# A later count in one wait of ScalarE: the first attended copy of each pair of heads waits for the output products of its own step

## The edit

The count that ScalarE's copy of the attended values waits for, in step j = 0 of a pair, goes from 8g - 8 to 8g - 4; in the steps j = 1, 2 and 3 it stays. In the first pair the step j = 0 has no such copy.

```diff
@@ -1204,7 +1204,7 @@
                 for j in range(4):
                     n = 4 * g + j
                     if not (is_first(g) and j == 0):
-                        attended_hi(n - 1, 8 * g - 4 + (4 if j == 3 else -4 if j == 0 else 0), prev(j))
+                        attended_hi(n - 1, 8 * g - 4 + (4 if j == 3 else -4 if j == 0 else 0) + (0 if j else 4), prev(j))
                     if not (last and j >= 2):
                         k_hi(n + 2, *after(g, j, 2))
                         if due(n - j % 2):
```

## What the kernel has to compute

```python
x = _rmsnorm(hidden_states, ln_weight)
h_q = (x @ w_q.T).reshape(b, lq, H, DH)
h_k = (key_value_states @ w_k.T).reshape(b, lk, H, DH)
h_v = (key_value_states @ w_v.T).reshape(b, lk, H, DH)
score = jnp.einsum('bqhd,bkhd->bhqk', h_q, h_k)
score = score + position_bias[None]
score = jnp.where(m, score, -jnp.inf)
score = jax.nn.softmax(score, axis=-1)
score = jnp.where(m, score, 0.0)
attn = jnp.einsum('bhqk,bkhd->bqhd', score, h_v).reshape(b, lq, H * DH)
out = attn @ w_out.T
return hidden_states + out
```

## Where the time went without the edit

| | |
|---|---|
| median of 3 runs | 1033.08 us (1032.78 to 1035.7) |
| time of the profiled execution | 1033.08 us |
| its span in the profile | 1031.3 us |
| mean granted TensorE clock | 0.988 |
| TensorE (PE) busy | 994.4 us, 96% |
| VectorE (DVE) busy | 808.1 us, 78% |
| ScalarE (ACT) busy | 520.3 us, 50% |
| GpSimd (POOL) busy | 554.9 us, 54% |

### Its profile

The page is one execution under the profiler, slowest core; times in us unless marked ns, Lnnn a source line. Parts: engine busy times, 40 slices in busy tenths (PEclk is TensorE's granted clock), DMA queues, the critical chain, the costliest instruction groups (busy, mean ns, idle before and its releaser), DMA issues.

```text
span 1031.3 us, 18059 instructions
## 1 busy us (share of the span) xinstructions
PE 994.4 (96%) x5664; PEld 863.2 (84%) x5664; DVE 808.1 (78%) x1389; ACT 520.3 (50%) x1279; POOL 554.9 (54%) x507
## 2 busy tenths in 40 slices
PE   8999999999999978999999999999999998899995
PEld 7887888799999967888888888888888887678784
DVE  6868776665566469999999999999999999663616
ACT  7744444432222236666666666666656565353261
POOL 0345775653454348665676666676566675262204
PEclk9999999999999989999999999999999998999998
DMA  7543444354443363333334233333223331100011
GB/s 265 181 147 122 169 169 155 132 215 168 160 164 143 124 223 109 92 102 107 104 104 127 86 97 99 122 104 118 96 87 104 126 123 44 53 21 1 1 41 41
DMA packets 57585, 119.81 MB, mean 116 GB/s; under 512 B 7232, under 2 KB 11328, under 8 KB 57536
## 3 DMA queue, kind: packets, MB, share of 16 engines
q1 hardware_dynamic: 57536, 119.19, 34.3%
HBM read 83.51 MB, written 35.65 MB: 116 GB/s over the span
## 4 chain that ended last, share of the span: by engine, by line
PE 64%; DVE 9%; issue 4%; POOL 2%; ACT 1%; DVEq 0%; POOLq 0%; ACTq 0%
PE psum L1772 18%; PE psum L1774 17%; PE psum L1773 17%; PE psum L1778 7%; PE psum L1779 3%; PE psum L1934 2%; DVE nmax L1433 1%; DVE acc L1457 1%; DVE smx L1429 1%; DVE nmax L1431 1%; DVE smx L1427 1%; DVE rest L1450 1%; DVE esum L1440 0%; DVE pt L1336 0%; DVE mix L1336 0%
## 5 line engine op out<-in xcount | busy, mean ns | idle before, releaser
L1772 PE MATMUL psum<-mix,av_hi 128*128 128x256 f32 (+1 forms) x512 | 179.4, 350 | 3.5 <-POOL mix L694 1.9
L694 POOL TENSOR_TENSOR mix<-kf,mix 128x512 fp32r<-128x512 f32 x64 | 83.3, 1301 | 164.8 <-ACT mix L924 164.8
L1772 PEld LDWEIGHTS psum<-mix,av_hi 128*128 128x128 f32 x512 | 97.9, 191 | 12.0 <-POOL mix L694 2.1
L1772 PE MATMUL psum<-xn_lo,ext_hi 128*128 128x512 f32 x256 | 104.5, 408 | 0.0
L1774 PE MATMUL psum<-mix,av_hi 128*128 128x512 f32 x256 | 101.5, 396 | 0.0
L1136 ACT ACTIVATE smx<-smx,nmax 128x128 f32<-128x128 f32 x256 | 99.1, 392 | 4.3 <-DVE nmax L1433 4.3
L1773 PE MATMUL psum<-mix,av_lo 128*128 128x512 f32 x256 | 101.0, 395 | 0.0
L1774 PE MATMUL psum<-xn_hi,ext_hi 128*128 128x512 f32 x256 | 100.8, 394 | 0.0
L1773 PE MATMUL psum<-xn_hi,ext_lo 128*128 128x512 f32 x256 | 100.4, 392 | 0.0
L924 ACT ACTIVATE mix<-psum 128x512 fp32r<-128x512 f32 x76 | 45.6, 599 | 100.4 <-PE psum L1774 97.6
L1457 DVE TENSOR_TENSOR acc<-psum,acc 128x512 f32<-128x512 f32 x128 | 87.0, 680 | 3.0 <-PE psum L1774 3.0
(11 more groups left out here) (251 smaller groups left out, 3199.7 us busy)
## 6 DMA issues: line engine op xcount, KB each, us to landing
kf<-k_blocks SPq DMA_DIRECT2D x64, 256.0 KB, 2.7
wvq_hi<-v_blocks SPq DMA_DIRECT2D x64, 256.0 KB, 2.9
raw<-in_wk SPq DMA_DIRECT2D x16, 512.0 KB, 3.6
k_blocks<-far SPq DMA_DIRECT2D x32, 256.0 KB, 2.3
raw<-in_wv SPq DMA_DIRECT2D x16, 512.0 KB, 4.4
v_blocks<-rows SPq DMA_DIRECT2D x32, 256.0 KB, 2.2
raw<-in_wq SPq DMA_DIRECT2D x16, 512.0 KB, 3.2
raw<-in_wo SPq DMA_DIRECT2D x16, 512.0 KB, 3.3
```

The costliest lines, as they stand in the source:

```text
L694: g.tensor_tensor(dst_lo, src, dst_hi, ALU.subtract).then_inc(s_lo, 1)
L1772: mm(out, lhs(0), rhs(1), start=first, stop=False)
```

## Forecast, written ahead of the run

TensorE, busy 50.00 of 50 us in the attention stage, was taken to bound the kernel, with VectorE at 48.61. The sum was 1033 + 54 (wait) + 21 (clock) = 1108 us, range 1084 to 1128.

## Timing with the edit

Change in run time: +9.3%.

The changed kernel takes 1131.37 us (median of 4 runs, 1126.65 to 1131.85) against 1033.38 us before: ratio 1.0934, 95% interval 1.09 to 1.0967. It is slower, as forecast, but by 98 us and not by 75, and so above the range.

The account below looks back on a forecast made before the run.

Parts of the forecast that it names:

- The wait: First step of a pair: TensorE's attended products begin at 639.2, not 635.61; 3.6 us in 15 of 16 pairs, 54 us.
- What the higher count asks for: ScalarE's copy of attended values, first step: 8g-4 instead of 8g-8 adds the two output products of the same step.
- VectorE: After the delayed copies in a pair's first step: late by some 4.2 us, about 0.6 in hand, adds little.
- The clock: TensorE after each new gap: at most 2.5 us lost to a lower clock, estimated 1.4 on average, 21 us in all.
- The rival in which the copy's wait is met early: TensorE runs far enough ahead, five copies fit before the attended products; time stays 1033 us; within 0.3% given 0.02.

## Review

### Why the prediction was wrong: the wait was sized right, the clock at half its price

**The cause.** The changed count makes ScalarE's copy of the attended values wait for output products that TensorE runs in the same step. The copies behind it in ScalarE's order include the probabilities that TensorE's next product needs. So TensorE stands idle 3.50 us in 15 of 16 pairs (3.42 in the last), and the clock falls to half each time. Of the 98 us that the change costs, 15 x 3.67 = 55 are the wait and 15 x 2.69 = 40 the clock; nearly 3 more arose in the first pair, which the change does not touch. With the gap filled by 14 matmuls whose results nobody reads, the wait stayed, the clock stayed at 1.00 in the stage of the pairs, and the kernel took 1090.33 us instead of 1131.37.

**The wait: right.** The prediction put the end of the output products, four copies at 0.52 us from start to start, one of 0.60 and VectorE's 0.68 in a row, and got 3.6 us of delay; it measured 3.67. That the order behind the waiting copy makes the price was right too: with that copy put last, the gap shrank from 3.50 to 2.23 us. The Trainium skill, "TensorE: Matmul & The Clock Gate", section "Architectural detail: the array is 16× 32×32, not 1× 128×128", calls ScalarE's queue strictly first in, first out; the trace agrees, the five copies start in program order, 0.48 to 0.52 us apart, once the first is released.

**What the higher count asks for: told too short.** The prediction called the difference of the two counts the two output tiles of the same step. The counts differ by four tiles; two belong to the step before. Asking for those two alone left the time at 1034.43 us against 1034.44, so the sum was not touched. It also called a step two heads' worth of work, where a step is one head for four sequences; the sum did not use that.

**VectorE: right.** It was to be late by 4.2 us and add little. It idled 4.21 us ahead of its first operation in this step, and from 400 to 970 us TensorE waited for it outside the gaps only twice, once in the first pair and once in the last, where it waited before the change too. With the gap filled and the clock kept up, a pair grew by 3.79 us, 0.1 more than the wait.

**The clock: the step that failed.** The prediction put the loss by the clock at an estimate of 1.4 us for an average gap, 21 us in all. It measured 2.69 us in most pairs and up to 3.24, some 40 us in all. Two things went wrong. First, the most that a gap can cost was put at 2.5 us, by taking the mean clock of two windows of 5 us at the end of the pairs in the kernel before, 0.55 and 0.77, and TensorE's busy time in them. Windows of 1 us over the same place (busy us of PE, PEld, DVE, ACT and POOL; clock, DMA, GB/s) show that the first mean is too high for this, as it takes in time in which TensorE was idle at full clock:

```profile
870.00:871.00 1.00, 0.01 (x1) 0.00 (x0) 1.00 (x1) 0.60 (x1) 1.00 (x1) 0.74 0.00 0
871.00:872.00 1.00, 0.05 (x1) 0.05 (x1) 1.00 (x1) 0.00 (x0) 1.00 (x2) 0.50 0.00 0
872.00:873.00 1.00, 1.00 (x3) 0.81 (x4) 1.00 (x3) 0.00 (x0) 1.00 (x1) 0.50 0.17 26
...
877.00:878.00 1.00, 1.00 (x8) 0.76 (x7) 0.53 (x1) 0.03 (x1) 0.00 (x0) 0.85 0.40 160
```

TensorE began there at 871.95 and the clock came back at about 877.3: 5.35 us of work at half clock, so 2.7 us lost. That is what a new gap cost: in the pair whose trace was read, TensorE worked 5.6 us at half clock after it. So one fall had its full price already in the trace of the kernel before, and the prediction took nearly that price for a bound. Second, it then took little more than half of it, 1.4 us, for "an average gap", and no row gave a reason for that. At 3.50 us of idleness the clock fell in all fifteen pairs: the first matmul behind the gap took 0.58 us each time, and 0.39 or less where the gap was filled. With 2.69 in place of 1.4 the sum is 1033 + 54 + 40 = 1127 us, within the range; most of the 4 us that it still lacks arose in the first pair. A lower average would have fitted a shorter gap: with a wait for the first tile alone, about 2.1 us of idleness, the clock held in 8 of 14 pairs.

On the two levels, the Trainium skill, "TensorE: Matmul & The Clock Gate", section "What's actually happening", says that the clock has a half and a full rate and that activity releases the half rate. The trace agrees: windows of 1 us read 0.50 or 1.00, and other values only where the clock switches (0.66, 0.93), and it came back while TensorE was busy.

**The other side.** The rival in which the copy's wait is met early deserved the little weight that it got: ScalarE waited 126.7 us for the output products at this copy, in 15 waits.

### What to carry to other kernels

The price of a wait on an in-order engine is read from what stands behind it: find the next thing the limiting engine needs, and add the copies in between. Here a higher count that the limiting engine had already reached cost nothing, and one that it reaches only by its next piece of work cost that whole chain. Where the limiting engine is TensorE and ran without a gap before, a new gap can have a second price in the clock. At 3.50 us it was paid in every pair of the loop, at 2.1 to 2.2 us in about half of them; so the full price of a fall, read from a place where the clock fell, is multiplied by the number of gaps that bring one. Before a count is raised or lowered, list which step's work each unit of it stands for.

### What the runs showed of the hardware

Idle gaps of one length did not always bring the clock down. In the run with a wait for the first tile alone the gap was 2.04 to 2.15 us, and pairs took 33.6 us (8), about 35.1 us (5) or 36.7 us (1). With the copy put last it was 2.23 us in every pair, and pairs took about 33.7 us (7), 35.25 us (4) or 36.8 us (3). With gaps of 3.42 to 3.50 us the clock fell in 15 of 15. What decides among the short gaps stays open. And work that nobody needs paid: 14 matmuls more in each of 15 gaps made the changed kernel 41 us faster, since they kept the clock up.
